# Two node sets of one-hots in buffers, and VectorE's node work spread over the next two groups

### What is the reference?

```python
x_ij = h[idx_j] * Wij                                       # one message per edge
agg  = jax.ops.segment_sum(x_ij, idx_i, num_segments=n_atoms)
out  = ssp(agg @ Wo1 + bo1) @ Wo2 + bo2                     # ssp(v) = softplus(v) - log 2
x    = _layernorm(x + out, axis=-1)
```

### What does the change do?

There are now two pairs of one-hot buffers, one for even and one for odd windows; the fourth half lies in `middle`. VectorE may build the one-hots of window w once TensorE has used the same half of window w - 2. In VectorE's program, `layer_max` and `layer_sum` of group g - 1 each stand one window later among the one-hots of group g, and `layer_rows0` stands a group later, after the first two windows. TensorE's order and all instructions' shapes stay.

```diff
-        m_hot = [flat[:, k * 1280:(k + 1) * 1280].rearrange("p (c d) -> p c d", d=P) for k in range(2)]
+        m_hot = [[v.rearrange("p (c d) -> p c d", d=P) for v in pair] for pair in (
+            (flat[:, 0:10 * P], flat[:, 10 * P:19 * P]), (flat[:, 19 * P:29 * P], middle[:, 4096 - 9 * P:4096]))]
...
                 for half, (c0, c1) in enumerate(HALVES):
-                    if w:
-                        dve.wait_ge(s["m_hot_used"], 2 * w + half - 1)
-                    nc.vector.tensor_tensor(m_hot[half][:, 0:c1 - c0, :], ...
+                    if w >= 2:
+                        dve.wait_ge(s["m_hot_used"], 2 * (w - 2) + half + 1)
+                    nc.vector.tensor_tensor(m_hot[w % 2][half], ...
...
             def message_sums():
-                for g in range(NG + 1):
+                for g in range(NG + 2):
                     ws = range(g * GW, (g + 1) * GW) if g < NG else []
-                    h = g - 1
-                    for w in ws[0:3]:
+                    for w in ws[0:2]:
                         message_hots(w)
-                    if h >= 0:
-                        layer_max(h)
-                    for w in ws[3:6]:
+                    if g >= 2:
+                        layer_rows0(g - 2)
+                    for w in ws[2:4]:
                         message_hots(w)
-                    if h >= 0:
-                        layer_sum(h)
+                    if 1 <= g <= NG:
+                        layer_max(g - 1)
+                    for w in ws[4:6]:
+                        message_hots(w)
+                    if 1 <= g <= NG:
+                        layer_sum(g - 1)
                     for w in ws[6:7]:
                         message_hots(w)
-                    if h >= 0:
-                        layer_rows0(h)
...
-                        ins = nc.tensor.matmul(..., m_rows[w % 3][:, c, 0:F], m_hot[half][:, c - c0, :],
+                        ins = nc.tensor.matmul(..., m_rows[w % 3][:, c, 0:F], m_hot[w % 2][half][:, c - c0, :],
```

More of the change, by code:

```diff
@@ L1410, in message_hots @@
                 for half, (c0, c1) in enumerate(HALVES):
-                    if w:
-                        dve.wait_ge(s["m_hot_used"], 2 * w + half - 1)
-                    nc.vector.tensor_tensor(m_hot[half][:, 0:c1 - c0, :], m_rows[w % 3][:, c0:c1, F:F + 1].broadcast_to([P, c1 - c0, P]),
+                    if w >= 2:
+                        dve.wait_ge(s["m_hot_used"], 2 * (w - 2) + half + 1)
+                    nc.vector.tensor_tensor(m_hot[w % 2][half], m_rows[w % 3][:, c0:c1, F:F + 1].broadcast_to([P, c1 - c0, P]),
                                             iota_row[:, :].unsqueeze(1).broadcast_to([P, c1 - c0, P]), ALU.is_equal).then_inc(s["m_hot_ready"], 1)
             def message_sums():
-                for g in range(NG + 1):
+                for g in range(NG + 2):
                     ws = range(g * GW, (g + 1) * GW) if g < NG else []
-                    h = g - 1
-                    for w in ws[0:3]:
+                    for w in ws[0:2]:
                         message_hots(w)
-                    if h >= 0:
-                        layer_max(h)
-                    for w in ws[3:6]:
+                    if g >= 2:
+                        layer_rows0(g - 2)
+                    for w in ws[2:4]:
                         message_hots(w)
-                    if h >= 0:
-                        layer_sum(h)
+                    if 1 <= g <= NG:
[4 more added lines that the diff above has]
+                        layer_sum(g - 1)
                     for w in ws[6:7]:
                         message_hots(w)
-                    if h >= 0:
-                        layer_rows0(h)
             def layer_max(g):
@@ L1880, in message_window @@
                     for c in range(c0, c1):
-                        ins = nc.tensor.matmul(wide(1 + 2 * (g % 2))[:, j * P:(j + 1) * P], m_rows[w % 3][:, c, 0:F], m_hot[half][:, c - c0, :],
+                        ins = nc.tensor.matmul(wide(1 + 2 * (g % 2))[:, j * P:(j + 1) * P], m_rows[w % 3][:, c, 0:F], m_hot[w % 2][half][:, c - c0, :],
                                                start=c == 0, stop=c == c1 - 1 and half == 1)
```

### Where does the old version spend its time?

The page is one execution under the profiler, slowest core; times in us unless marked ns, Lnnn a source line. Parts: engine busy times, 40 slices in busy tenths (PEclk is TensorE's granted clock), DMA queues, the critical chain, the costliest instruction groups (busy, mean ns, idle before and its releaser), DMA issues.

```text
span 2514.8 us, 60924 instructions
## 1 busy us (share of the span) xinstructions
PE 2041.1 (81%) x19505; PEld 1791.8 (71%) x19505; DVE 1623.7 (65%) x4221; ACT 958.4 (38%) x1452; POOL 1496.3 (60%) x1470
## 2 busy tenths in 40 slices
PE   4687777777777777898876878769999987999993
PEld 2466666666666666776766877758999876999983
DVE  8798999999899988999984555642222242222226
ACT  1377777777777778555550111130000012000000
POOL 0076666666666667777771000147777767777762
PEclk9888888888888899778787989889999998999996
DMA  8334444444444444333326555525666642666651
GB/s 269 106 123 144 136 146 146 140 142 144 147 139 143 148 143 148 88 85 85 86 76 234 213 209 188 190 106 168 218 219 219 216 163 84 219 220 218 216 162 53
DMA packets 184616, 396.15 MB, mean 158 GB/s; under 512 B 75367, under 2 KB 105669, under 8 KB 178239
## 3 DMA queue, kind: packets, MB, share of 16 engines
q1 hardware_dynamic: 139455, 300.74, 36.8%
q0 software_dynamic: 45056, 94.07, 11.8%
HBM read 257.42 MB, written 137.20 MB: 157 GB/s over the span
## 4 chain that ended last, share of the span: by engine, by line
PE 57%; DVE 16%; issue 11%; ACT 10%; POOL 4%; DMA 1%; DVEq 1%; ACTq 0%; POOLq 0%; SPq 0%
PE ps L1801 19%; PE ps L1881 8%; PE ps L1648 6%; PE ps L1785 4%; PE ps L1740 4%; PE ps L1678 3%; ACT middle L869 3%; PE ps L1626 3%; ACT middle L867 2%; ACT root L889 2%; PE ps L1654 2%; POOL ring L756 2%; DVE ring L1413 2%; DVE aggT L1140 1%; DVE early L1314 1%
## 5 line engine op out<-in xcount | busy, mean ns | idle before, releaser
L720 POOL DMA_INDIRECT m_dram<-early,add_idx x832 | 872.8, 1049 | 455.3 <-issue 434.0
L1801 PE MATMUL ps<-middle,early 128*128 128x256 bf16 x4998 | 572.5, 274 | 0.0
L1801 PEld LDWEIGHTS ps<-middle,early 128*128 128x128 bf16 x4998 | 493.4, 101 | 55.9
L1371 DVE TENSOR_TENSOR aggT<-ps,aggT 128x32 f32 x576 | 110.4, 192 | 468.9 <-PE ps L1785 408.8
L1648 PE MATMUL ps<-early,wf 21*128 21x128 f32 x1664 | 276.8, 313 | 113.7 <-DVE middle L1241 49.4
L1648 PEld LDWEIGHTS ps<-early,wf 21*128 21x128 f32 x1664 | 234.7, 214 | 171.2 <-issue 133.8
L756 POOL DMA_INDIRECT ring<-x_dram,idx_stage x288 | 272.5, 946 | 87.6 <-issue 83.3
L756 POOL DMA_INDIRECT ring<-h_dram,idx_stage x288 | 272.1, 945 | 87.6 <-issue 84.3
L1678 PE MATMUL ps<-wf,middle 128*128 128x128 f32 x1664 | 281.9, 324 | 0.0
L1654 PE MATMUL ps<-ring,early 32*128 32x128 f32 x1664 | 279.8, 315 | 0.0
L1678 PEld LDWEIGHTS ps<-wf,middle 128*128 128x128 f32 x1664 | 251.3, 231 | 16.1 <-issue 5.8
(11 more groups left out here) (224 smaller groups left out, 3602.4 us busy)
## 6 DMA issues: line engine op xcount, KB each, us to landing
middle<-a_dram SPq DMA_DIRECT2D x102, 768.0 KB
a_dram<-root SPq DMA_DIRECT2D x119, 448.0 KB
root<-m_dram SPq DMA_DIRECT2D x33, 1254.0 KB, 5.6
middle<-a_dram SPq DMA_DIRECT2D x34, 832.0 KB
aggT<-m_dram SPq DMA_DIRECT2D x16, 1254.0 KB, 5.6
ring<-h_dram SPq DMA_DIRECT2D x832, 16.0 KB
m_dram<-early,add_idx POOLq DMA_INDIRECT x832
early<-in_edge_weight SPq DMA_DIRECT2D x103, 128.0 KB
```

What stands on the lines that cost most here:

```text
L720: nc.gpsimd.indirect_dma_start(out=m_dram[:, :], out_offset=bass.IndirectOffsetOnAxis(ap=add_idx[:, v, j:j + 1], axis=0), in_=msg[:, v % 4 ...
L1801: ins = nc.tensor.matmul(ps[:, 1 - u // 4, 0:SPAN], xs[:, k, w, :], a_ring[:, w, :], start=w == 0 and k == 0, stop=w == NW - 1 and k == 2)
```

### What were the times without the change?

| what | value |
|---|---|
| median of 3 runs | 2521.17 us (2512.82 to 2522.47) |
| profiled execution's own time | 2516.55 us |
| its span | 2514.8 us |
| TensorE matmul busy | 2041.1 us (81%) |
| VectorE busy | 1623.7 us (65%) |
| ScalarE busy | 958.4 us (38%) |
| GpSimd busy | 1496.3 us (60%) |
| chain that ended last: L1881 (message sums) | 8% |
| chain that ended last: L1413 (one-hots) | 2% |

### What was expected?

TensorE and VectorE waiting for each other bound the message sums: idle 49.7 us plus some ten restarts of about 2.3 us make 72 us at most, less 14 us remaining, so 2521 - 58 = 2463 us, range 2451 to 2483 us.

### What happened to the run time?

Change in run time: -2.7%.

The kernel after takes 2450.72 us (median of 4 runs, 2448.94 to 2454.46), beside 2518.65 us for the kernel before (4 runs, 2512.82 to 2522.47). The ratio is 0.9734, with a 95% interval of 0.971 to 0.9758: 67.9 us less.

What follows compares the result with a forecast made beforehand.

Steps and rivals of the forecast that it cites:

- waiting for each other: Message sums, 1341 to 1646 us: TensorE busy 255.3 of 305 us, 49.7 us idle; VectorE busy only 186.3 us.
- The stop behind the normalised rows: In later groups TensorE stops 5.78 us behind the normalised rows, plus about 2.5 us of slow clock.
- a group later this result would be long there: Moving VectorE's normalisation a group later means its ScalarE result is long there; no separate size given.
- The stop behind the maximum: In later groups TensorE stops 3.15 us behind the maximum, plus about 2.5 us of slow clock.
- some ten slow restarts: TensorE's slow clock after stops: some ten restarts of about 2.3 us, counted as saved beside 49.7 us idle.
- what remains: Start, tail, half window behind the moments, one-hots stretched beside GpSimd, VectorE's waits for loads: 14 us left unsaved.
- a bound of 72 us: Most the message sums could save: TensorE's idle 49.7 us plus some ten slow restarts of about 2.3 us.
- The way to slower: Every one-hot stretched, at 3.0 us each: a group takes 50 us instead of 47, kernel about 2539 us; slower 0.02.

### Why the prediction held, and where it was off

**The main cause: TensorE had been stopped twice a group by VectorE's place in its own program, and the new order removes both stops.** VectorE stood in front of a result that was not there yet, and the one-hots that TensorE needed next stood behind it. The new order puts the maximum one window later and the normalisation two windows later. With the new order alone, and the one pair of one-hot buffers of before, the kernel took 2461.59 us against 2517.32 us, and the message-sum stage 246.8 us against 303.4 us. With the buffers alone, and the old order, it took 2514.7 us. The full change takes 2450.72 us.

**What bounded the stage.** The prediction read TensorE and VectorE as waiting for each other, with neither full. This was right: TensorE's idle time in the stage fell from 48.1 to 4.4 us, with not one instruction less to do.

**The stop behind the normalised rows.** The prediction priced it at 5.8 us of idle time plus about 2.5 us of slow clock. With the normalisation alone put back to the end of its group, the five stops of 5.78 us returned and the stage lost 39.2 us, or 7.8 us each. VectorE waits there for a result that comes late: ScalarE makes the inverse deviation behind its copy of the group's sums, and the copy needs TensorE's last window. The prediction said that a group later this result would be long there. The step moves by only two windows, and in five groups of the kernel after the result is there 1.8 to 4.6 us before VectorE asks for it, which is enough.

**The stop behind the maximum, a term that went without a reason.** The prediction named two things that the change does: it lets VectorE work two windows ahead, and it moves the normalisation. It did not name the later place of the maximum, and still counted the idle time behind the maximum among what goes. The kernel with just the two things that it named, and the maximum at its old place, took 2477.65 us: its stage was 41.3 us shorter than before, not 64.65, and six stops of 1.59 to 3.15 us stood behind the maximum. The other 23.3 us come from moving the maximum by one window. So the forecast of 58 us came close partly by luck, since a lead of two windows does not remove this stop. The moments, which stand at the same place in both kernels, still stop TensorE for 0.41 us a group.

**The clock.** The prediction counted some ten slow restarts of about 2.3 us, 23 us in all. The same 1982 passes took 21.0 us less busy time, at a granted clock of 0.99 instead of 0.91. The total was nearly right, the count was not: in the timeline of the kernel before, all five stops of 5.78 us are followed by slow passes, but only two of the four stops of 3.14 or 3.15 us and neither of the two of 1.59 us. These seven cost 2.0 to 2.8 us each, 17.6 us in all; the rest of the 21.0 us is not assigned here. With the buffers alone, 20 passes after a stop of 5.78 us took 4.61 us, 230 ns each. In the kernel after, 20 passes take 2.40 us, 120 ns each, when TensorE has not stopped: nearly the ratio of 1.2 to 2.4 GHz. The Trainium skill, TensorE: Matmul & The Clock Gate, section "What's actually happening", says that the slow state is the default and that activity releases it. By that rule, fewer stops give back busy time as well, and the trace agrees.

**The step that was mis-sized: what remains.** From a bound of 72 us the prediction took 14 us for the start, the tail, the moments, one-hots stretched beside GpSimd, and waits for loads, and so forecast 58 us saved and 2463 us. The stage saved 64.65 us, so about 7 us remained of the 72. VectorE waited 62.8 us for loads, but only 1.9 us of it reached TensorE, in two stops of 1.36 and 0.56 us. The moments cost TensorE six times 0.41 us. One-hots stretched beside GpSimd cost some 8 us with one pair of buffers and no stop of TensorE with two. The forecast had not worked out that the second pair would absorb just this, though it named the lead. The measured 2450.72 us stands at the very bottom of the range of 2451 to 2483 us. The medians differ by 67.9 us, of which the stage explains 64.65.

**What the buffers do.** The prediction let lead and order work together and gave neither its share. Of the stage's 64.65 us, the order alone makes 56.5, the buffers alone 3.0, and the buffers on top of the order 8.1. A larger lead is emptied like a smaller one where the leading engine waits for something that depends on the trailing engine's last work.

**The way to slower.** It supposed that every one-hot would take 3 us with more running at once. The median of half of the one-hots, those from one row area into the first buffer area, was 1.49 us, and VectorE's busy time in the stage fell from 184.7 to 178.3 us.

### What carries over to other kernels?

Where an engine works ahead for another, look in its program for waits on results that hang on the other engine's most recent work; here each emptied the lead, with two pairs of buffers as with one. Move such a step back in the program by as much as its result is late (here two windows for the normalisation, one window for the maximum), and only then size the buffers for the short disturbances that remain. Ask of each stop by itself which part of the change removes it. Price a stop of TensorE as its idle time plus the slow passes behind it: here 7.8 us for 5.8, while behind stops of 1.6 us no slow passes followed.

### What did the runs show of the hardware?

VectorE and GpSimd waited for each other in turn, a whole instruction at a time. The timeline of the kernel after:

```profile
1525.02 1.15 DVE L1440 SCALAR_TENSOR_TENSOR middle<-ps,bo_log,aggT 128x896 f32<-128x896 f32 x1
...
1525.30 1.89 POOL L739 TENSOR_TENSOR dst_idx<-x_sb,early 128x896 f32<-128x896 f32 x1 [29.13 <-ACT early L927]
...
1526.08 2.46 DVE L1414 TENSOR_TENSOR ring<-root,iota_row 128x1280 f32<-128x1280 f32 x1
1527.15 3.14 POOL L745 TENSOR_TENSOR early<-dst_col,early 128x896 bf16<-128x896 f32 x1
1528.46 3.05 DVE L1414 TENSOR_TENSOR middle<-root,iota_row 128x1152 f32<-128x1152 f32 x1
```

GpSimd's first instruction ends at 1527.19, and the one-hot that started at 1526.08 ends 1.35 us after that, at 1528.54. GpSimd's second (1.88 us at the end of this node work in the kernel before, when VectorE is not building one-hots) ends 1.75 us after that, at 1530.29, and the next one-hot 1.22 us later, at 1531.51. So the durations of 2.46, 3.14 and 3.05 us look like a wait followed by the usual work, not like slower work. The Trainium skill, SBUF — State Buffer, section "Who interferes with whom", says that a VectorE instruction with two inputs in SBUF contends with a GpSimd instruction that reads SBUF, and that such contention is an exclusive lock; the trace agrees. The maximum reads one tensor from PSUM and one from SBUF. With the new order and one pair of buffers it ran from 1537.80 for 1.14 us in the middle of a GpSimd instruction; in the kernel before it took 1.15 us at 1387.95, with GpSimd idle.

The cost of the slow clock behind equal stops also varied: with the normalisation put back to the end of its group, after five stops of 5.78 or 5.79 us, the next two windows took between 10.1 and 11.5 us instead of 8.8.
